# A transformer block on one core: packed small products, a shorter gate, and scores ahead of the output projection

**Profile.** How to read it: one execution, slowest core, us unless ns; L and a number is a source line. 1 busy time by engine, 2 the same in 40 slices (tenths; PEclk the granted TensorE clock), 3 DMA queues, 4 the chain that set the end, 5 groups by cost and what they waited for, 6 DMA issues and landing times.

```text
span 233.6 us, 5795 instructions
## 1 busy us (share of the span) xinstructions
PE 205.9 (88%) x2436; PEld 176.4 (76%) x2436; DVE 154.6 (66%) x329; ACT 114.4 (49%) x191; POOL 118.3 (51%) x92
## 2 busy tenths in 40 slices
PE   0379899799999999999999999997995897988784
PEld 0379758798798899877988998677884765978553
DVE  2667799996877869957278696472699941236322
ACT  3354356823713244898162448981415684233550
POOL 6539959888850016789820168898460300820000
PEclk9999999999999999999999999999998876999999
DMA  6699923200012200000463000004600000430002
GB/s 215 208 340 323 370 78 98 89 0 3 0 49 90 93 3 1 4 0 3 45 138 93 0 3 0 3 3 48 135 4 1 0 0 3 48 45 0 3 0 90
DMA packets 10857, 15.33 MB, mean 66 GB/s; under 512 B 2288, under 2 KB 6544, under 8 KB 10832
## 3 DMA queue, kind: packets, MB, share of 16 engines
q1 hardware_dynamic: 8384, 11.91, 15.5%
q0 software_dynamic: 2160, 3.05, 7.7%
q10 hardware_dynamic: 288, 0.01, 0.1%
HBM read 11.17 MB, written 3.80 MB: 64 GB/s over the span
## 4 chain that ended last, share of the span: by engine, by line
PE 60%; DVE 17%; POOL 7%; issue 5%; DMA 5%; ACT 4%; DVEq 0%; POOLq 0%; ACTq 0%; SPq 0%
PE ps_F L537 7%; PE ps_S L631 7%; PE ps_F L539 7%; PE ps_F L538 7%; PE ps_A L537 6%; PE ps_A L539 6%; PE ps_A L538 6%; PE ps_F L711 5%; PE ps_S L723 3%; DMA act<-in_L_attn_wk 2%; POOL qr L446 2%; PE ps_S L611 2%; DVE small L1159 2%; PE ps_A L564 2%; POOL rot L442 2%
## 5 line engine op out<-in xcount | busy, mean ns | idle before, releaser
L490 POOL TENSOR_TENSOR pr<-pr,small 128x512 f32<-128x512 f32 x16 | 16.5, 1050 | 50.4 <-DVE small L1169 50.4
L864 ACT ACTIVATE pbd<-pr 32x512 f32<-32x512 f32 x52 | 32.7, 629 | 6.1 <-DVE pr L1175 5.5
L482 POOL DMA_INDIRECT out<-y,row_at x12 | 18.9, 1575 | 15.0 <-ACT y L864 11.9
L457 POOL TENSOR_TENSOR kbd<-kr,cst 128x512 f32<-128x512 f32 x16 | 21.0, 1340 | 2.7 <-PE ps_F L546 2.6
L442 POOL TENSOR_TENSOR rot<-rot,cst 128x512 f32<-128x512 f32 x14 | 18.1, 1293 | 7.6 <-DVE rot L1125 7.5
L1078 DVE TENSOR_TENSOR xc<-ps_S,xc 128x512 fp32r<-128x512 f32 x10 | 6.8, 682 | 22.0 <-ACT xc L864 22.0
L1147 DVE TENSOR_TENSOR kbd<-kr,cst 128x512 f32<-128x512 f32 x16 | 19.1, 1223 | 2.4 <-POOL kr L446 2.4
L537 PE MATMUL ps_A<-xc,wqT 128*128 128x256 f32 x64 | 18.2, 284 | 2.7 <-DVE xc L1078 2.7
L537 PE MATMUL ps_F<-xc,woT 128*128 128x256 f32 x64 | 18.2, 284 | 1.6 <-DVE xc L1078 1.6
L948 ACT ACTIVATE act<-ps_F 128x512 f32<-128x512 f32 x32 | 16.5, 602 | 5.1 <-PE ps_F L711 5.1
L537 PE MATMUL ps_F<-x,w2T 128*128 128x256 f32 x64 | 18.3, 287 | 0.0
(11 more groups left out here) (159 smaller groups left out, 624.6 us busy)
## 6 DMA issues: line engine op xcount, KB each, us to landing
xs<-in_x SPq DMA_DIRECT2D x4, 512.0 KB, 7.1
xt<-in_xT SPq DMA_DIRECT2D x4, 512.0 KB, 3.4
out<-xt SPq DMA_DIRECT2D x3, 512.0 KB, 3.0
pbd<-in_L_attn_wq SPq DMA_DIRECT2D x2, 512.0 KB, 4.9
act<-in_L_attn_wk SPq DMA_DIRECT2D x1, 1024.0 KB, 5.6
act<-in_L_attn_wv SPq DMA_DIRECT2D x1, 1024.0 KB, 8.7
act<-in_L_attn_wo SPq DMA_DIRECT2D x1, 1024.0 KB, 8.9
out<-xt SPq DMA_DIRECT2D x2, 256.0 KB, 2.2
```

Of the source, the lines that this page charges most:

```text
L457: pool.tensor_tensor(kbd[:, t, c, :, :].rearrange("p b (h s) -> p b h s", h=HG), kv.unsqueeze(2).to_broadcast([P, BT, HG, T]), con("head") ...
L482: pool.indirect_dma_start(out=out, out_offset=bass.IndirectOffsetOnAxis(ap=row_at[:, g, c:c + 1], axis=0), in_=y[:, c, :], in_offset=None, ...
L490: pool.tensor_tensor(pr[:, i, :, :], pr[:, i, :, :], mx[:, i, :].unsqueeze(2).to_broadcast([P, NH // 2, T]), ALU.mult).then_inc(normed, 1)
L864: return sc.activation(dst, src, ACT.Copy)
```

**Timings so far.**

- median of 3 runs: 235.06 us (234.99 to 236.34)
- profiled execution, its own time: 235.35 us
- its span in the trace: 233.6 us
- mean granted clock of TensorE: 0.978
- busy: PE, DVE, ACT, POOL: 205.9, 154.6, 114.4, 118.3 us
- moved by the DMA engines: 15.33 MB

**Computes.**

```python
x = x + attn(cond(x, itok_B_0_30, cond_w), wq, wk, wv, wo)
x = x + ffn(cond2(x, itok_B_0_7, W, Wr, A, B), up, down, perm)
# x: (32 sequences, 32 positions, 512)
def cond(x, subjects, weights):               # one 32x32 matrix per sequence
    return einsum('bct,bcd->bdt', x, weights[subjects])
def attn(x, wq, wk, wv, wo):                  # 32 heads of 16, RoPE, causal softmax
    ...
    return einsum('btc,dc->btd', out, wo)
def cond2(x, language_ids, W, Wr, A, B):      # E = 8 experts, rank R = 16
    base = einsum('btd,od->bto', x, W)
    logits = einsum('btd,ed->bte', x, Wr) + 5.0 * one_hot(language_ids)
    topw, topi = top_k(logits, 2)
    gates = sum(one_hot(topi) * softmax(topw))
    return base + 2.0 * einsum('bter,bte,eor->bto', einsum('btd,erd->bter', x, A), gates, B)
def ffn(x, up, down, perm):                   # 16 blocks: 32 -> 128 (exact gelu) -> 32
    t = x[:, perm]; ...; return t[:, argsort(perm)]
```

**Modification.**

1. **cond.** The block matrices hold pairs of sequences: 64 rows by 64 columns. Each 128x128 product of 128 columns becomes two of 64 rows and 64 columns, on the upper and the lower rows, into two banks. `blocks` is two instructions and no longer four. Its two results are now halves by row group, complete only when both tiles are done.
2. **Masks.** Each of the two mask products takes 32 rows (at 0 and at 64) instead of 128.
3. **q and k.** The products run over k outside and over the two column blocks inside.
4. **Router.** It is taken out of lora_down: four plain f32 products of one chunk each, from `xt` and an unsplit rT padded to 32 columns, into four column groups; the product that turns the logits (`pick`) adds the four.
5. **Gates.** Ranks by pairwise comparison: 11 small DVE instructions instead of 20.
6. **Order.** scores(g + 1, 0) stands before wo_proj(g) and scores(g + 1, 1) behind it, with their softmax. In group 3 the first scores and the value products use ring A; the blocks of tile 0 are ACT's alone, those of tile 1 DVE's and POOL's; add_rows(1), the zeroing of `kbd` and add_rows(2) change their places. In the last FFN the router stands between halves of lora_down, the base products are split in halves of k, W1 and a chunk of the result use ring A, and y is split and put back by chunks.
7. **Start.** x is loaded ahead of wq, and wq's second half waits for the first gather.

```diff
@@ sync
+            load_x(0)
             sp.dma_start(raw["wq"][:, 0:2, :], wq_rows[:, 0:2, :]).then_inc(d_w["wq"], 16)
-            load_x(0)
+            sp.wait_ge(d_wg[0], 16)
             sp.dma_start(raw["wq"][:, 2:4, :], wq_rows[:, 2:4, :]).then_inc(d_wq2, 16)
-            for t in range(GT):
-                sp.wait_ge(d_wg[t], 16)
+            sp.wait_ge(d_wg[1], 16)
...
@@ gpsimd
+            def probs_half(i):
+
+                pool.wait_ge(normed, 4 * G)
+                pool.wait_ge(d_out[G - 3], 16 * KC)
...
+                pool.wait_ge(turned, 4 * (G - 1) + i + 3)
+                pool.wait_ge(kbd_zero, i + 1)
+                for b in range(2, BT):
+                    at = slice(T * b, T * b + T)
+                    pool.tensor_copy(pbd_of(G - 1, 1, i)[at, :, b, :], pT(2 + i)[at, :, :]).then_inc(pbd_p, 1)
...
@@ tensor
                 for c in range(KC):
-                    last = pe.matmul(bank(it)[:, P * c:P * c + P], xs[:, g % XS, t, P * c:P * c + P],
-                                     wbd[:, t, :, :], start=True, stop=True)
-                last.then_inc(s_full(it), 1)
+                    for r, it in enumerate(its):
+                        rows = slice(P // 2 * r, P // 2 * r + P // 2)
+                        at = P * c + P // 2 * t
+                        last = pe.matmul(bank(it)[:, at:at + P // 2], xs[rows, g % XS, t, P * c:P * c + P],
+                                         wbd[rows, t, :, :], start=True, stop=True, skip_group_check=True)
+                        if t == GT - 1 and c == KC - 1:
+                            last.then_inc(s_full(it), 1)
...
-                    pe.matmul(bank(it)[:, :], ident_b[:, :], mask_b[:, :].unsqueeze(1).to_broadcast([P, NH // 2, T]),
+                for r, it in enumerate(its):
+                    rows = slice(P // 2 * r, P // 2 * r + T)
+                    pe.matmul(bank(it)[:, :], ident_b[rows, :, :],
+                              mask_b[rows, :].unsqueeze(1).to_broadcast([T, NH // 2, T]),
...
+                for k in range(KC):
+                    last = pe.matmul(bank(it)[T * k:T * k + T, 0:N], rT[:, k, :], xt[:, g % 2, k, :],
+                                     start=True, stop=True, skip_group_check=True)
+                last.then_inc(s_full(it), 1)
...
+                if more:
+                    scores(g + 1, 0)
                 wo_proj(g, 0)
                 wo_proj(g, 1)
+                if more:
+                    scores(g + 1, 1)
...
+            low, high = (0, 1), (2, 3)
+            lora_down(G - 1, 0)
+            router(G - 1)
+            experts_base(G - 1, 0, low)
+            experts_base(G - 1, 1, low)
             turn_logits(G - 1)
-            for c in range(1, KC):
-                experts_base(G - 1, c)
+            lora_down(G - 1, 1)
+            experts_base(G - 1, 0, high)
+            experts_base(G - 1, 1, high)
             turn_gates(G - 1)
+            experts_base(G - 1, 2)
             experts_lora(G - 1, 0)
+            experts_base(G - 1, 3)
+            ffn_up(G - 1, 0)
             experts_lora(G - 1, 1)
-            ffn_up(G - 1, 0)
             ffn_up(G - 1, 1)
...
@@ vector, gates_top and gates_out
+                gate(ve.tensor_reduce(m1, L, AX_X, ALU.max))
+                ve.tensor_tensor(odds, L, w(m1), ALU.subtract).then_inc(gap, 1)
...
+                gate(ve.tensor_tensor(over, L.unsqueeze(2).to_broadcast(pairs), L.unsqueeze(3).to_broadcast(pairs),
+                                      ALU.subtract))
+                tie = con("tie").rearrange("p (e f) -> p e f", e=E).unsqueeze(1).to_broadcast(pairs)
+                gate(ve.tensor_tensor(over, over, tie, ALU.is_ge))
+                gate(ve.tensor_reduce(rank, over, AX_X, ALU.add))
...
+                gate(ve.scalar_tensor_tensor(out=top, in0=rank, scalar=1.5, in1=odds, op0=ALU.is_lt, op1=ALU.mult))
+                gate(ve.tensor_reduce(total, top, AX_X, ALU.add))
+                gate(ve.reciprocal(inverse, total))
```

More of the change, by code:

```diff
@@ L182, in build @@
         permf = cut(KC)
-        L, eq, cand, oh1, oh2 = (cut(GT, E) for _ in range(5))
-        L2 = cut(GT, E)
-        m1, m2, i1, e2, g1, g2 = (cut(GT) for _ in range(6))
+        L, odds, rank, top = (cut(GT, E) for _ in range(4))
+        m1, total, inverse = (cut(GT) for _ in range(3))
         ids = sb("ids", [P, 3, TILES], I32)
@@ L669, in turn_logits @@
                 for t in range(GT):
-                    last = pe.transpose(bank(it)[:, E * t:E * t + E], lg[:, P * t:P * t + P], ident[0:E, 0:E])
+                    last = pe.matmul(bank(it)[:, E * t:E * t + E], lg[:, P * t:P * t + P], con("pick"),
+                                     start=True, stop=True)
                 last.then_inc(s_full(it), 1)
@@ L762, in _ @@
             cond(1, 1)
+            scores(0, 1)
             for g in range(G):
@@ L855, in _ @@
             pe.wait_ge(unperm_ready, KC)
-            for half in range(2):
-                for i in range(2):
-                    unpermute(half, i)
+            pe.wait_ge(y_hi, 1)
+            for i in range(2):
+                unpermute(0, 0, i, first=True)
+                unpermute(1, 0, i)
+            wait_read(pe, S_down(G - 1, 0))
+            for i in range(2):
+                unpermute(0, 1, i)
+                unpermute(1, 1, i)
+            for i in range(2):
+                pe.wait_ge(y_hi, 2)
+                unpermute(2, 0, i)
+                pe.wait_ge(y_hi, 3)
+                unpermute(3, 0, i)
+                pe.wait_ge(y_low, 1)
+                unpermute(2, 1, i)
+                pe.wait_ge(y_low, 2)
+                unpermute(3, 1, i, last=True)
         @block.scalar
@@ L1279, in gate_h @@
+                for t in range(GT):
+                    last = ve.tensor_scalar(gex[:, t, :, :], top[:, t, :].unsqueeze(2).to_broadcast([P, E, R]),
+                                            inverse[:, t:t + 1], SCALING, ALU.mult, ALU.mult)
+                last.then_inc(gex_ready, 1)
             def gate_h(g):
```

538 lines of the change are left out of this document (297 added, 241 removed).

**Predicted.** Transfers and their chain bound the start, TensorE work the middle, waits the last two stretches. 158.5 to the middle's end + 28.0 + 30.9 = 217.4 of span, + 1.75, less 0.3 for the median: 219.0 us, range 215 to 224.

**After the run.** The kernel now needs 4.8% less time.

The changed kernel takes 224.09 us (median of 10 runs, 222.29 to 225.76) against 235.02 (233.76 to 236.34) for the kernel before. The ratio is 0.9521, with a 95% interval of 0.9482 to 0.956: 4.8% faster. The forecast was 219.0 us, with a range of 215 to 224. The sign came, and two thirds of the size (10.9 of 16.0 us); the median lies at the upper end of the range, 0.1 us past it and 5.1 above the forecast.

The account below looks back on a forecast made before the run.

Parts of the forecast that it names:

- Start: Up to 42.4 us: wk's landing sets the end; +0.2 us, bounds -0.4 to +0.9.
- Middle: 42.4 to 159.4 us, costed by TensorE work: 117.01 us before, 115.89 forecast.
- Router: Middle: twelve 256-column matmuls become four in column groups; 0.63 us saved per stage, -1.3 for two.
- Cond: Middle, first products in half rows: weight loads bound them; +0.1 us per stage, +0.2 for two.
- Masks: Middle, mask products on 32 rows: 0 us, between -0.25 and +0.1 each, with a change of form charged.
- rival B: Packing is as good as its column count: cond 0.9 us less, twice, six masks 0.2; 216.0 us, chance 0.13.
- End of the stretch: End of the middle: scores(3, 0), 1.6 us, fills TensorE's 1.59 us wait for the attention output's split.
- Last attention stage: 159.42 to 199.24 us: softmax ahead of the projection, shorter gates, full clock; 39.8 to 28.0 us, 11.8 saved.
- Tail: Last 34.4 us: reordered last FFN, 1.6 us waited at the gates behind the table load; 30.9 us, 3.5 saved.
- rival A: The clock falls again in the last attention stage, some 3.5 us more: 222.5 us, chance 0.22.
- Rival C: VectorE or GpSimd become the bound, with late copies or gates in all three groups: +4, 223 us, chance 0.17.
- D: Slower: clock at half from the start of the last attention stage, 46 us of TensorE work doubling; 265 us, chance 0.03.

Follow-up runs that it names:

- e2_cond: Changed kernel with the first products (cond) back at 128 rows by 128 columns, eight a group, the changed start orders kept; 222.66 us.
- e9_gather: Changed kernel with w2b gathers not waiting for wk, 128-row first products and a dummy exponential ahead of the last h_out; 219.58 us, ratio to before 0.9355.
- e11_halfcols: Changed kernel with first products of groups 2 and 3 streaming 32 of 64 columns; cond to masks 1.90 us against 1.94, in one execution.
- e10_gatherfill: Changed kernel with the edits of e9_gather plus 12 unread identity products on TensorE ahead of cond; 219.61 us.
- e8_gates: Changed kernel with the gates of before on VectorE, 20 small instructions instead of 11; 229.84 us.
- e7_late: Changed kernel with group 3's first scores and their softmax behind the output projection again; 229.2 us.
- e3_fill: Changed kernel plus unread identity products on TensorE, 12 ahead of cond and 8 between cond and wq; 224.91 us.
- e6_ordfill: Changed kernel with the start's orders of before, packed first products kept, and unread products on TensorE, 12 ahead of cond and 5 behind; 223.38 us.
- e4_exp: Changed kernel with one dummy exponential on ScalarE ahead of the last group's h_out, so the table load falls in idle time; 221.75 us.

**Why the prediction was right or wrong.**

**Start: the step that failed.** The text named wk's landing as what sets 42.41, put +0.2 on it and +0.9 as the worst. It was +2.73. The gathers behind wk began 0.35 us later, close to that term, and in the profiled execution they are not what ended last. The path had it wrong: beside the one through wk, the gathers and GpSimd there is one through TensorE's q and VectorE, and it took over. TensorE was at half speed in wq until 20.76, and the working had no term for the clock in the start. VectorE got the second bank of q 3.37 us later than before. Of these 2.5 are 26 products at a spacing of 0.213 instead of 0.118 us, and 0.9 the later start of wq (15.20 against 14.30): 0.1 from the gathers of cond's weights, which were to be 0.3 to 0.5 us earlier, 0.2 from cond's products, and 0.6 from a longer wait for its result (2.02 against 1.46). VectorE's last rope came 3.15 us later. Behind it 1.12 us are gained, as VectorE's 128x512 multiplication there took 0.68 instead of 1.80 us, and the packed form costs the 0.70 priced above: +2.73 in all. I had worked out cond's cost in TensorE time alone: that it takes two banks at once, and delivers both halves last, is in the order but not in my sum. Either path alone holds the start near 45. An early clock and cond's form of before gave 0.1 us while the gathers waited for wk (e2_cond); taking that wait away as well gave 3.4 against the changed kernel (e9_gather). The reverse, the wait taken away with a late clock, wasn't run.

**Middle: right in kind, 0.8 us too small.** *Router:* 0.63 a stage forecast, 1.41 to 0.65 measured, 0.76. *Cond:* +0.1 forecast, +0.13 measured. With the masks in the new form behind it, 128 rows take 1.98 (e9_gather, 63.66 to 65.64), so cond itself gains 0.04 a group by the packed form; e11_halfcols shows that its columns are not what bounds it. The whole middle is 0.4 us longer in e2_cond, e9_gather and e10_gatherfill (115.5 to 115.6 against 115.1), of which these steps explain 0.1; the rest is open. The Trainium skill (TensorE: Matmul & The Clock Gate, LDWEIGHTS) has a load take columns/1.2 ns whatever the rows; by it sixteen loads are an estimated 1.71 us. The trace agrees: the loads come in pairs, one on each row group, 0.11 us apart. *Masks:* forecast 0, measured -0.21 for each pair, four times in this stretch: 0.8. I had charged them a change of form. The scores behind them are in half rows already, so the change may be paid once for both; no run separates the two. This is the part of rival B that came true. *End of the stretch:* scores(3, 0) fills the wait of 1.59 and takes 1.41, as forecast. These terms add up to 0.4 us more than was measured; where that went I have not found.

**Last attention stage: 28.0 forecast, 28.18 measured.** The gates were ready at 13.71 (forecast 13.7), TensorE asked at 13.93 (13.9). The cover of 0.2 was real: in e8_gates the gates were ready 1.5 us later, and TensorE passed them 1.45 us later. Of the 11.64 us saved, e7_late gives 4.7 to the softmax ahead of the projection and e8_gates 1.7 to the shorter gates. The clock was half for 3.41 and 6.83 us there before; at the prices of e3_fill and e6_ordfill that is an estimated 4.7. The remaining 0.5 is less than the router's 0.76 alone, so these shares are good to some 0.3 us. The centre of 28.0 also hides a slip: 23.4 for the second half, 2.9 and 1.5 make 27.8 and not 27.5, so with the 0.5 for hand-offs the working gives 28.3.

**Tail: 30.9 forecast, 32.06 measured.** The wait at turn_gates behind the table load was forecast at 1.6 and is 1.89. The gates were ready at 13.26 instead of 12.8, mostly because h_out began at 10.15 and not 9.8. Another 0.5 us goes in the ladder: TensorE waits 0.8, 0.4 and 0.8 us for copies and gelus, and the unpermute starts at 24.66, not 23.6.

**From span to median: rival A, given 0.22.** I took 0.3 us off the forecast because the profile before lay above its median. The profile after lies 1.8 below its own. Nine of the twelve executions have a mean clock below 1.0. The falls that are recorded in the last attention stage have no long wait ahead of them: from 176.00 to 183.17 TensorE was busy 6.72 of 7.17 us in e3_fill, whose clock then fell, and the same 6.72 in the changed kernel, whose clock did not. Those in the tail stand behind the wait at turn_gates. "PEclk 1.0 through 160 to 190" is thus right for that one and not for every execution: six of the twelve profiles behind the change have a fall in the last attention stage. A fall somewhere should have been the likeliest case.

Of the signs to look for: cond at 1.94, the router at 0.57 (below the 0.7 to 0.9 given), the masks at 0.32 (0.5 given), no wait at the third projection, scores(3, 0) ahead of it, and turn_gates waited for in the tail behind a table load. By the letter, TensorE did wait over 1 us between 43 and 158: 1.2 us up to 45.14. It is the wait that ended at 42.41 before, moved with the start; behind it there is none. Rival C did not come: VectorE and GpSimd kept up wherever the text had 0.2 us of cover. Nor did D.

**What to carry to other kernels.**

Where a stretch is bound by a chain across engines, look for the second chain that ends just behind it (here TensorE's q and VectorE's ropes, behind wk, the gathers and GpSimd), and cost every edit by what it does to both, with a term for the clock. Relieve two suspects together before either is cleared: each may hide the other. An instruction that later ones follow at a fixed distance is a useful marker, but the chain view has to say whether it is on the path. And when a narrow form replaces a wide one, count the weight loads and the banks it holds, not its columns. A span of one profiled execution at the full clock is a lower edge for a kernel whose clock can fall, not its median.

**What the runs showed of the hardware.**

- The granted clock rises and falls at different moments in executions of the same work. Five kernels have one and the same start (after, e4_exp, e7_late, e8_gates, e11_halfcols), and their first record of the full clock stands at 19.4 to 21.4 us; in e4_exp it fell again at 43.3, in the others not. A fall of 3.4 us costs 1.6 to 1.8 in the last attention stage.
- GpSimd slows beside VectorE. In the changed kernel the same addition of 128x512 on GpSimd takes 1.29 us at 22.90, where VectorE was idle until 23.61, and 2.16 at 25.82, where VectorE was busy throughout, with wv's split and the next rope:

```profile
22.90 1.29 POOL L471 TENSOR_TENSOR qr<-qr,rot 128x512 f32<-128x512 f32 x1
...
25.82 2.16 POOL L471 TENSOR_TENSOR qr<-qr,x 128x512 f32<-128x512 f32 x1
```

- From two masks of 32 rows, on different row groups, to the next instruction are 0.32 us, where two masks of 128 rows took 0.53.
- cond split over two row groups took 1.94 us on TensorE against 1.98 in one piece, and cost 0.7 us of the start by its waits, as its two banks must be free together and are ready together.
